# Attention on one core: sums in three blocks over two steps, and maxima taken by twos and ones

### What does this kernel compute?

```python
def _attn(q, k, v):
    scale = 1.0 / math.sqrt(HEAD_DIM)
    scores = jnp.einsum('bqhd,bkhd->bhqk', q, k) * scale
    w = jax.nn.softmax(scores, axis=-1)
    out = jnp.einsum('bhqk,bkhd->bqhd', w, v)
    B, Lq = (out.shape[0], out.shape[1])
    return out.reshape(B, Lq, D_MODEL)
```

### What does the change do?

The maxima go by pieces of one bank (512 elements) through a ring of four banks, one piece behind each score. VectorE reduces the pieces behind a step's third and fourth score in one operation, and those behind the first and second singly; before the steps begin it takes them by twos. (The steps begin at piece number 4 KT + 18, so that the index `n % HG` is 2 behind a step's first score.) The sums of a step stay in two half blocks in even steps, behind the second and the fourth score; in odd steps they are one whole block behind the third score. In the last unit they are whole, behind the fourth. The lead of the maxima goes from ten pairs to eighteen pieces, and the transpose of the maxima stands behind a step's second score if the step is even, behind its third if it is odd.

```diff
@@ -42,9 +42,10 @@
 QT = CH // P
 NU = NG * NCH
 LOADS = HALVES * 4
-LEAD = 10
-TURN_LEAD = 5
+LEAD = 18
+TURN_LEAD = 8
 TURN_STEPS = 3
+GROUPS = (2, 0, 1, 1)
 NCONST = 16 * 2 * HALVES
 CREDIT = 8
 MASK_BIAS = -1.0e30
@@ -673,16 +674,16 @@
     return [(i * CH, CH) for i in range(whole)], (nk - rest, rest)
 
 
-def max_pairs(nk):
+def max_stream(nk):
 
     whole, (_, rest) = piece_keys(nk)
     out = []
     for u in range(NU):
         for i in range(HP):
             for qt in range(QT):
-                out += [("part", u, i, qt, k) for k in range(len(whole))]
+                out += [("part", u, i, qt, k, e) for k in range(len(whole)) for e in range(HALVES)]
                 if rest and qt == 1:
-                    out.append(("rest", u, i, 0, len(whole)))
+                    out += [("rest", u, i, 0, len(whole), e) for e in range(HALVES)]
     return out, len(out) // NU
 
 
@@ -700,17 +701,20 @@
     whole, (rest_key, rest) = piece_keys(nk)
     NP = len(whole) + (rest > 0)
     items = HG * QT
-    stream, PER_UNIT = max_pairs(nk)
+    stream, PER_UNIT = max_stream(nk)
     FIRST = PER_UNIT + LEAD
-    assert PER_UNIT == 2 * KT
+    assert PER_UNIT == HG * KT
     turn_step = [(u - 1) * KT + KT - TURN_STEPS for u in range(NU)]
 
 
+    def turn_head(G):
+        return 2 + G % 2
+
     def turn_turn(u):
-        return u + (HG * turn_step[u] + HALVES if u else 0)
+        return u + (HG * turn_step[u] + turn_head(turn_step[u]) if u else 0)
 
     def score_turn(h):
-        return h + 1 + sum(HG * turn_step[u] + HALVES <= h for u in range(1, NU))
+        return h + 1 + sum(HG * turn_step[u] + turn_head(turn_step[u]) <= h for u in range(1, NU))
 
     with ExitStack() as ctx:
         m.uid += 1
@@ -725,14 +729,14 @@
         mparts = sb("mparts", [PARTS * items, 2, P], F32R)
         scores = ctx.enter_context(nc.psum_tensor(f"at{m.uid}_scores", [P, 3, CH], F32))
         acc = ctx.enter_context(nc.psum_tensor(f"at{m.uid}_acc", [P, CH], F32))
-        mxp = ctx.enter_context(nc.psum_tensor(f"at{m.uid}_mxp", [P, 2, HALVES, CH], F32))
+        mxp = ctx.enter_context(nc.psum_tensor(f"at{m.uid}_mxp", [P, 4, CH], F32))
         LAST = (NU - 1) * HG * KT
 
         def score_bank(h):
 
             if h < LAST:
                 return scores[:, score_turn(h) % 3, :]
-            return mxp[:, (h - LAST) % 7 // 2, (h - LAST) % 7 % 2, :] if (h - LAST) % 7 < 4 else scores[:, (h - LAST) % 7 - 4, :]
+            return mxp[:, (h - LAST) % 7, :] if (h - LAST) % 7 < 4 else scores[:, (h - LAST) % 7 - 4, :]
 
         def turn_before(h):
 
@@ -768,25 +772,24 @@
 
         @block.tensor
         def _(pe):
-            def take_pair(n):
-
-                what, u, i, qt, part = stream[n]
+            def take_piece(n):
+
+                what, u, i, qt, part, e = stream[n]
                 g = u % NG
-                pe.wait_ge(s_mt.sem, s_mt.at(n - 1))
+                rows = slice(HALF_ROWS * e, HALF_ROWS * e + MAX_ROW)
+                pe.wait_ge(s_mt.sem, s_mt.at(n - 3))
                 if n == u * PER_UNIT:
                     pe.wait_ge(s_q[u % QRING].sem, s_q[u % QRING].at(16 * LOADS * (u // QRING + 1)))
                     pe.wait_ge(s_k[g // 2].sem, s_k[g // 2].at(16 * LOADS))
-                for t in range(1 if what == "part" else QT):
-                    for e in range(HALVES):
-                        rows = slice(HALF_ROWS * e, HALF_ROWS * e + MAX_ROW)
-                        if what == "part":
-                            key, width = whole[part]
-                            last = pe.matmul(mxp[:, n % 2, e, 0:width], qst[rows, u % QRING, i, qt * P:(qt + 1) * P],
-                                             kst[rows, g, i, key:key + width], start=True, stop=True)
-                        else:
-                            last = pe.matmul(mxp[:, n % 2, e, t * rest:(t + 1) * rest],
-                                             qst[rows, u % QRING, i, t * P:(t + 1) * P],
-                                             kst[rows, g, i, rest_key:nk], start=True, stop=True)
+                if what == "part":
+                    key, width = whole[part]
+                    last = pe.matmul(mxp[:, n % 4, 0:width], qst[rows, u % QRING, i, qt * P:(qt + 1) * P],
+                                     kst[rows, g, i, key:key + width], start=True, stop=True)
+                else:
+                    for t in range(QT):
+                        last = pe.matmul(mxp[:, n % 4, t * rest:(t + 1) * rest],
+                                         qst[rows, u % QRING, i, t * P:(t + 1) * P],
+                                         kst[rows, g, i, rest_key:nk], start=True, stop=True)
                 last.then_inc(s_mx.sem, 1)
 
             def turn(u):
@@ -809,21 +812,21 @@
                 return pe.matmul(score_bank(h)[0:r, :], kst[rows, U % NG, j // 2, s * P:s * P + r],
                                  qst[rows, U % QRING, j // 2, :], start=True, stop=True)
 
-            def weigh(G, half):
+            def weigh(G, q0, q1):
 
                 U, s = divmod(G, KT)
                 g = U % NG
                 r = tile_rows(nk, s)
-                queries = slice(half * CH // 2, (half + 1) * CH // 2)
-                if half == 0:
+                queries = slice(q0, q1)
+                if q0 == 0:
                     pe.wait_ge(s_p.sem, s_p.at(score_turn(HG * G + HG - 1) + 1))
                     if s == 0:
                         pe.wait_ge(s_acc.sem, s_acc.at(U))
                 for j in range(HG):
                     last = pe.matmul(acc[32 * j:32 * j + 2 * DH, queries], vst[0:r, s, g * HG + j, :],
-                                     probs[0:r, G % 2, j, queries], start=(s == 0 and half == 0),
-                                     stop=(s == KT - 1 and half == 1))
-                if half == 1:
+                                     probs[0:r, G % 2, j, queries], start=(s == 0 and q0 == 0),
+                                     stop=(s == KT - 1 and q1 == CH))
+                if q1 == CH:
                     last.then_inc(s_av.sem, 1)
 
             def project_v(t):
@@ -841,8 +844,8 @@
                 if n == PER_UNIT + TURN_LEAD:
                     pe.wait_ge(s_tk.sem, s_tk.at(KT))
                     turn(0)
-                take_pair(n)
-                if n % 2 == 1 and t < KT:
+                take_piece(n)
+                if n % 3 == 2 and t < KT:
                     project_v(t)
                     t += 1
             assert t == KT
@@ -854,21 +857,25 @@
                 U, s = divmod(G, KT)
                 if s == 0:
                     pe.wait_ge(s_mi.sem, s_mi.at(32 * (U + 1)))
-                for j in (1, 0, 3, 2):
+                ahead = U < NU - 1
+                for k, j in enumerate((1, 0, 3, 2)):
                     score(U, s, j, h).then_inc(s_st.sem, 1)
                     order.append(j)
                     h += 1
-                    if j % HALVES and n < len(stream):
-                        take_pair(n)
+                    if n < len(stream):
+                        take_piece(n)
                         n += 1
-                    if G and j == 0:
-                        weigh(G - 1, 0)
-                    if j == 0 and G in turn_step[1:]:
+                    if ahead and G and G % 2 == 0 and k == 1:
+                        weigh(G - 1, 0, CH // 2)
+                    if ahead and G % 2 and k == 2:
+                        weigh(G - 1, 0, CH)
+                    if G in turn_step[1:] and k == turn_head(G) - 1:
                         turn(turn_step.index(G))
-                if G:
-                    weigh(G - 1, 1)
-            for half in range(2):
-                weigh(NU * KT - 1, half)
+                if ahead and G and G % 2 == 0:
+                    weigh(G - 1, CH // 2, CH)
+                if not ahead:
+                    weigh(G - 1, 0, CH)
+            weigh(NU * KT - 1, 0, CH)
 
 
         @block.scalar
@@ -896,7 +903,7 @@
                 r = tile_rows(nk, s)
                 act.wait_ge(s_av.sem, s_av.at(G - 1))
                 for h in range(HG * G, HG * G + HG):
-                    if h == HG * G + HALVES and G in turn_step[1:]:
+                    if h == HG * G + turn_head(G) and G in turn_step[1:]:
                         save_max(turn_step.index(G))
                     act.wait_ge(s_st.sem, s_st.at(score_turn(h) + 1))
                     nc.scalar.activation(probs[0:r, G % 2, order[h], :], score_bank(h)[0:r, :], ACT.Exp,
@@ -925,20 +932,29 @@
                                                in1=mcols[:, u % 2, 0, :].bitcast(F32), op0=ALU.mult,
                                                op1=ALU.subtract).then_inc(s_m2.sem, 1)
 
-            for n in range(len(stream)):
-                what, u, i, qt, part = stream[n]
-                if n == u * PER_UNIT:
+            n = 0
+            while n < len(stream):
+                what, u, i, qt, part, e = stream[n]
+                step = HALVES if n < FIRST else GROUPS[n % HG]
```

(24 more changed lines are left out.)

### Where does the old version spend its time?

The page is one execution under the profiler, slowest core; times in us unless marked ns, Lnnn a source line. Parts: engine busy times, 40 slices in busy tenths (PEclk is TensorE's granted clock), DMA queues, the critical chain, the costliest instruction groups (busy, mean ns, idle before and its releaser), DMA issues. The chain is left out here.

```text
span 4415.2 us, 80670 instructions
## 1 busy us (share of the span) xinstructions
PE 4093.8 (93%) x33368; PEld 1994.7 (45%) x33368; DVE 3362.0 (76%) x3912; ACT 2941.2 (67%) x5460; POOL 244.9 (6%) x192
## 2 busy tenths in 40 slices
PE   5899999879999897999988999879999997999998
PEld 3333333433333473333346678733333343333347
DVE  5899999489999457999943224479999947999954
ACT  2488888538888633888852323328888862888864
POOL 2000000100000111000010000020000012000012
PEclk9899999989999998999998989989999998999999
DMA  5200000130000013000000010040000004000000
GB/s 191 78 13 13 13 9 9 46 109 17 13 13 13 24 37 102 14 13 16 10 12 30 1 41 1 11 144 10 13 13 13 10 20 136 13 14 16 13 20 25
DMA packets 79388, 144.38 MB, mean 33 GB/s; under 512 B 15629, under 2 KB 33614, under 8 KB 76715
## 3 DMA queue, kind: packets, MB, share of 16 engines
q1 hardware_dynamic: 71144, 119.66, 8.7%
q10 hardware_dynamic: 7878, 19.57, 1.6%
HBM read 94.90 MB, written 44.27 MB: 32 GB/s over the span
## 5 line engine op out<-in xcount | busy, mean ns | idle before, releaser
L934 DVE TENSOR_REDUCE at_mpart<-at_mxp 128x2 f32<-128x1024 f32 x2176 | 2645.2, 1224 | 164.1 <-PE at_mxp L784 139.3
L902 ACT ACTIVATE at_probs<-at_scores 128x512 f32<-128x512 f32 (+1 forms) x4377 | 2375.4, 596 | 351.9 <-PE at_scores L809 263.9
L784 PE MATMUL at_mxp<-kst,qst 62*128 62x512 f32 x4352 | 1548.9, 456 | 97.4 <-PEq L474 61.2
L809 PE MATMUL at_scores<-qst,kst 64*128 64x512 f32 (+1 forms) x4377 | 1631.4, 452 | 1.0 <-ACT at_probs L902 1.0
L823 PE MATMUL at_acc<-at_probs,at_vst 128*32 128x256 f32 (+1 forms) x18176 | 1455.6, 392 | 36.6 <-ACT attn L879 22.6
L809 PEld LDWEIGHTS at_scores<-qst,kst 64*128 64x128 f32 (+1 forms) x4377 | 660.8, 184 | 885.3 <-ACT at_probs L902 824.0
L823 PEld LDWEIGHTS at_acc<-at_probs,at_vst 128*32 128x32 f32 (+1 forms) x18176 | 360.7, 108 | 833.2 <-ACT at_probs L902 420.5
L784 PEld LDWEIGHTS at_mxp<-kst,qst 62*128 62x128 f32 x4352 | 618.1, 188 | 164.3 <-issue 87.5
L1077 DVE RECIPROCAL op_rd<-op_po 128x16 f32<-128x16 f32 x80 | 18.6, 233 | 232.8 <-PE op_po L1030 232.6
L1771 DVE TENSOR_TENSOR ex_hid_low<-ctxT,ex_hid_high 128x512 fp32r<-128x512 f32 x56 | 38.7, 691 | 140.5 <-ACT ex_hid_high L1706 140.5
L388 POOL TENSOR_SCALAR nm_xn<-x_sb,x_mean_var,nm_rstd 128x256 f32<-128x256 f32 x32 | 41.9, 1318 | 1801.6 <-DVE nm_rstd L369 1801.6
(11 more groups left out here) (233 smaller groups left out, 3885.3 us busy)
## 6 DMA issues: line engine op xcount, KB each, us to landing
q_parts<-pj_parts SPq DMA_DIRECT2D x40, 512.0 KB, 3.6
qst<-q_parts SPq DMA_DIRECT2D x300, 64.0 KB
k_parts<-pj_parts SPq DMA_DIRECT2D x34, 512.0 KB, 3.4
qst<-q_parts SPq DMA_DIRECT2D x300, 32.0 KB
kst<-k_parts ACTq DMA_DIRECT2D x12, 400.2 KB
kst<-k_parts SPq DMA_DIRECT2D x12, 400.2 KB
kst<-k_parts ACTq DMA_DIRECT2D x8, 512.0 KB
kst<-k_parts SPq DMA_DIRECT2D x8, 512.0 KB
```

The costliest lines, as they stand in the source:

```text
L784: last = pe.matmul(mxp[:, n % 2, e, 0:width], qst[rows, u % QRING, i, qt * P:(qt + 1) * P], kst[rows, g, i, key:key + width], start=True, ...
L809: return pe.matmul(score_bank(h)[0:r, :], kst[rows, U % NG, j // 2, s * P:s * P + r], qst[rows, U % QRING, j // 2, :], start=True, stop=True)
L902: nc.scalar.activation(probs[0:r, G % 2, order[h], :], score_bank(h)[0:r, :], ACT.Exp, scale=1.0 / DH ** 0.5).then_inc(s_p.sem, 1)
L934: nc.vector.reduce_max(mpart[:, u % 2, :, i * QT + qt, part], mxp[:, n % 2, :, 0:whole[part][1]], AX).then_inc(s_mt.sem, 1)
```

### How long did it take before?

| | before |
|---|---|
| median of 3 executions | 4416.07 us (4413.41 to 4418.09) |
| the profiled execution | 4417.04 us, span 4415.2 us |
| TensorE matmul busy | 4093.8 us, 93% |
| VectorE busy | 3362.0 us, 76% |
| ScalarE busy | 2941.2 us, 67% |
| reductions of pairs, L934 | 2176 of 1224 ns |
| exponentials, L902, from `scores` | 4377 of 596 ns |
| sums, L823 | 18176 matmuls, 1455.6 us busy |
| mean granted TensorE clock | 0.964 |

### What was expected?

A dependency cycle through VectorE's pair reduction and TensorE's whole block was to bound the loop: at 5.25 us for two steps, against 4.96, 0.145 more a step over 1,065 steps, 154 us, giving 4570 us, range 4400 to 4665.

### What happened to the run time?

Change in run time: +8.2%.

| | before | after |
|---|---|---|
| median | 4416.65 us (4413.41 to 4418.09, 4 runs) | 4778.84 us (4770.31 to 4781.51, 4 runs) |
| ratio | | 1.0821, 95% interval 1.0804 to 1.0838 |
| span of the profiled execution | 4415.2 us | 4779.7 us |
| TensorE matmul busy | 4093.8 us, 93% | 4282.0 us, 90% |
| VectorE busy | 3362.0 us, 76% | 3320.2 us, 69% |

The change costs 362 us, 8.2%. No engine has more to do that would explain it: VectorE and ScalarE are even a little less busy, and all three have a smaller share of the span. TensorE shows 188 us more, but not because it has more to do: it runs 28512 matmuls instead of 33368, and its three costliest groups (maxima, scores, sums; 1548.9, 1631.4 and 1455.6 us before) are all less busy. An instant counts once however many matmuls share it, and they share fewer now. The time went into waits.

What follows compares the result with a forecast made beforehand.

Steps and rivals of the forecast that it cites:

- TensorE set the pace before, at 2.48 us a step: Fifteen units of each attention phase that carry maxima: TensorE has no gap, 2.48 us a step, 4.96 for two.
- A merged block saves one half's overhead, 0.14 us: Odd steps' sums: a whole block takes 1.0 us, against 0.57 for a half, so TensorE needs 4.8 us for two steps.
- a lesser loop of 5.0 us: ScalarE: the half block after the even step's second score needs the exponential of the score behind the whole block; alone 5.0.
- The loop of dependencies: Odd step's whole block between third and fourth scores' jointly reduced pieces closes a cycle: 5.2 to 5.4 us for two steps.
- VectorE's part: In the cycle: pair reduction 1.13 us, two singles 1.20, even step's pair reduction 1.22 until its banks come free.
- the two short terms of TensorE: In the cycle: odd step's third piece 0.25 us, and fourth score with its piece 0.33 us.
- the hand-offs between the engines: Waits from one engine to the next in the cycle, put at 0.1 to 0.25 us.
- The 0.33 us: The cycle's term for TensorE's fourth score with its piece, behind the whole block.
- the same sum: Two steps at 5.25 us against 4.96: 0.145 more a step, over 1,065 steps 154 us, giving 4570 us.
- the forecast of little change: Last unit: whole sums change little, since ScalarE's 2.27 us of four exponentials nearly fill a step there.
- The strongest way to the other side: Loop: VectorE takes the pair early enough to free its banks; no stall, merged block's saving shows, 4345 us; faster 0.2.
- all 75 us from the steps: Merged block's saving in the loop: TensorE needs 4.8 us for two steps, over 1,065 steps 75 us less.

### Why the prediction had the direction and the cause right and the size wrong

**Main cause.** VectorE takes the pieces behind a step's third and fourth score in one operation, and in odd steps the whole block of sums stands between these two pieces. The operation cannot start before the block is done, and the two banks of the even step's pair, which TensorE needs to go on, come free only behind it and three more reductions. This loop takes 5.66 us for two steps; before the change two steps took 4.96, set by TensorE's own work. Letting VectorE take the first two pieces together instead, with TensorE's order untouched, brought 4778.8 us to 4396.6 us, which is more than the 362 us that the change cost. Keeping the pair across the block and joining the two singles instead left 4747.9 us. With the sums of every step in two half blocks again and the new grouping kept, the kernel took 4444.0 us. So neither the singles nor the whole block is to blame, only the block between two pieces that are reduced together.

The Trainium skill, page "Perfetto Trace Analysis", section "Optimizing Scalar/DVE Operations", says that breaking up instructions may let work be done sooner where VectorE is not saturated but causes bubbles elsewhere. Here that holds by place only: broken behind the first two scores, where nothing stood between the pieces, it gained nothing (4778.8 us with singles there, 4747.9 with all by twos); broken where the block stands it gained 351 us (4747.9 to 4396.6).

**TensorE set the pace before, at 2.48 us a step: right.** With half blocks put back its step was 2.48 us again.

**A merged block saves one half's overhead, 0.14 us: right.** Two halves took 0.57 us each, the whole one 1.00 (487.45 to 488.45 in the changed kernel). With the loop opened by the other grouping two steps took 4.87 us against 4.96, so 0.09 us arrives: three scores in a row with their pieces take 0.90 us instead of 1.0, and TensorE idles 0.19 us of two steps for the exponential of the score behind the whole block. That wait had been forecast, as a lesser loop of 5.0 us; measured it is 4.87.

**The loop of dependencies: its links were right, its length was not, and this is the step that failed.** The prediction put 5.2 to 5.4 us for two steps and reckoned the time with 5.25. Measured is 5.66. VectorE's part was as estimated: 1.13 + 0.60 + 0.60 + 1.22 = 3.55 us, and the whole block took the forecast 1.00. What was too small is the rest, the two short terms of TensorE and the hand-offs between the engines: 5.25 leaves 0.70 us for them, and they measured 1.11. In the changed kernel these are 0.06 us from the bank coming free to the third piece, 0.42 from that piece to the block (forecast 0.25), and 0.63 from the start of the fourth score with its piece to VectorE's start (forecast 0.33 and a hand-off). The 0.33 us was the spacing of a run of matmuls in flight, half of the 0.67 us that two scores with their maxima take. On a loop of dependencies a matmul counts from its start to its end and on to the engine that waits for it: here 0.50 us for the piece and 0.13 until VectorE starts. A row before the change had shown that length, a score of 0.50 us at 483.38. With 5.66 in place of 5.25 the same sum would have given 0.35 x 1065 = 373 us for the loop; it measured 341. The loops of the two attentions over 2048 keys grew by 85.6 and 84.8 us, 0.71 us for two steps, those of the three over 1601 keys by 56 to 58 us, under 0.6; why the latter lose less was not looked into.

The Trainium skill, page "PSUM — Partial Sum Buffer", section "Engine vs sequencer instructions", says that matmuls start and complete in program order. The changed kernel agrees, and the loop rests on it: the third piece waited for its bank until 487.03, and the block of sums behind it, which needs nothing from VectorE, started only at 487.45. The page "Perfetto Trace Analysis" of the Trainium skill, section "Identifying Performance Opportunities", says that the same gap repeated on the engine that should be saturated can mean that there is no room for the next tile, by buffer count or tile sizes. The trace agrees in the symptom: in every 5.66 us TensorE's weight loads wait 0.56 us for a bank of the maxima and VectorE waits 0.92. No buffer had to be added, though, as the other grouping in the same four banks opened the loop.

**The point was taken from the lower half of its own estimate.** With hand-offs between 0.1 and 0.25 us the prediction allowed 5.4 us and then used 5.25. Even 5.4 would have been too low: it gives 4651 us by the same sum.

**The run-up was left out.** The change places the projections of the values behind every third piece, where VectorE takes the pieces by twos, so that every other projection falls between two pieces of one reduction. The run-ups grew from 226.6 to 272.9 us; with the projections behind every fourth piece they took 221.9 us and the kernel 4727.9 us. Of the 46 us some 10 are, by estimate, a lower granted clock of TensorE in two of the five run-ups (0.66 in the second, 0.86 before the change). The prediction had looked for this pattern in the loop and not in the one other place where the diff changes the order.

**The last unit: the forecast of little change was wrong.** It rested on four exponentials taking 2.27 us, nearly a whole step. ScalarE's timelines in the last unit of the first attention, before the change and after it, where four banks of the maxima and three of the scores take turns:

```profile
796.94 2.36 ACT L902 ACTIVATE at_probs<-at_mxp 128x512 f32<-128x512 f32 x4
...
800.93 2.28 ACT L902 ACTIVATE at_probs<-at_mxp 128x512 f32<-128x512 f32 x4
```

```profile
888.86 2.28 ACT L909 ACTIVATE at_probs<-at_mxp 128x512 f32<-128x512 f32 x4
...
892.29 2.28 ACT L909 ACTIVATE at_probs<-at_mxp 128x512 f32<-128x512 f32 x4
```

Seven exponentials took 3.99 us before (800.93 less 796.94, 0.57 each) and 3.43 after (0.49 each). The 2.27 us of a step were ScalarE in TensorE's rhythm, and its own limit is lower. With whole sums ScalarE no longer pauses for scores, and the unit, from the copy of the sums of the unit before it to the end, takes 31.8 us instead of 36.1. Over the five attentions the last units fell from 160.0 to 140.6 us, by 19; the stretch behind the last maxima fell by 25, and the difference is the boundary moving with the shorter lead.

**The sum.** Forecast +154 us, all of it in the loop; measured +341 in the loop, +46 in the run-up, -25 behind it: +362, 4778.8 us. The predicted 4570 us and the top of the range, 4665, both lie too low, and the loop alone, at 4416.7 + 341, would have passed the top.

**The strongest way to the other side** was that the two banks come free early enough and the merged block's saving shows, 4345 us. With both causes of waiting mended the kernel took 4344.5 us. That the two agree is luck: the forecast had all 75 us from the steps, and measured are 42 us in the loop, 24 behind it and 5 in the run-up.

### What carries over to other kernels?

When two producer steps feed one consumer operation, everything that the producer does between them is in the consumer's start time, and the consumer's buffers stay taken for as long; group what stands next to each other, and look for this in every place where a change moves work, the run-up included. Spare time on each engine says nothing about it: by the estimates from before the change TensorE needed 4.8 us of its own for two steps, VectorE 4.7 and ScalarE less, and the loop took 5.66. To size such a loop add start-to-end times with the hand-off to the next engine, not the spacing of work in flight, and compare the loop with the busiest engine before adding shares.

### What did the runs show of the hardware that I had not expected?

ScalarE's exponential of 128x512 shows about 0.6 us from start to end in the steps, but starts follow each other 0.49 us apart when the scores lie ready. In the last unit after the change, where they always do, one shows 0.8 us and the starts are still 0.49 apart. In the steps before the change four took 2.27 us. The second and the third of them, shown by themselves:

```profile
484.47 0.59 ACT L902 ACTIVATE at_probs<-at_scores 128x512 f32<-128x512 f32 x1
...
485.16 0.60 ACT L902 ACTIVATE at_probs<-at_scores 128x512 f32<-128x512 f32 x1
```

With the first at 483.98 the starts are 0.49 and then 0.69 us apart: ScalarE paused for the third, and a pause this short (0.09 us) is hidden inside a merged row. So the row of "2.27 us for four" looked like a limit and was TensorE's rhythm.

VectorE's reductions behave alike: of 1024 elements one shows 1.22 us and takes 1.13 when queued, of 512 elements 0.68 and about 0.60, so a split of one into two costs some 0.07 us. Two steps with two pairs and four singles measured 5.66 us and with four pairs 5.60, as only one of the two splits lies on the loop.
